# A deformable convolution on one core: images' halves interleaved, no GpSimd sums, one distance tile in two clipped on VectorE

## Chip, core and metric

The kernel runs on one core of one Trainium2 chip. The core has five engines with queues of their own: TensorE (PE in the profile; its weight loads are PEld), VectorE (DVE), ScalarE (ACT), GpSimd (POOL) and SyncE (SP), which here only issues DMAs. The metric is the time of one execution on the device in microseconds. Lower is better. Everything is float32 but the offsets, which are carried as three bf16 parts each.

## What is computed

A network of four convolution layers with residual connections over a batch of 8 images of 32 channels and 128 x 128 pixels: a spectral convolution, a graph convolution, the layer in question (`L2_conv`), and a closing 3 x 3 convolution. The third layer takes the normalised image `x` and computes, per image, three branches that a 1 x 1 convolution fuses:

```python
plain = conv2d(x, conv_w, conv_b)                          # 3 x 3
offx, offy = offset_branch(x, ...), offset_branch(x, ...)  # 9 offsets per pixel each
s = grid_sample_zeros(x, wb + offx, hb)                    # bilinear along one axis only
dscx = einsum('bchwk,ock->bohw', s, dscx_w)                # and dscy, along the other axis
out = conv2d(concat([plain, dscx, dscy]), fus_w)           # then batch norm over the batch
```

Since a sample moves along one axis, a line of 128 pixels with one tap is a product of the line (channels x 128) with a 128 x 128 matrix of hat functions, clip(|distance|, 0, 1), with distance = offset + w - p. (The weights `Z` carry the minus sign, and the line totals `S` supply the 1 of 1 - clip.)

## The kernel before

The work is a sequence of stages, each of which ends with all engines. `depth_conv` computes the two depthwise convolutions for the offsets (`branch_x`, `branch_y`) and the fused plain 3 x 3 convolution (`plain`, in DRAM). `offsets` makes the offsets. `deformable` (from L1427) does the sampling and the fusion, `closing` the rest.

`deformable` has for each image two phases: `a == 0` works on the turned image `xt` (its lines are columns), `a == 1` on the image itself. A phase has `LINES` = 32 steps, and a step takes one line in each of four quarters `q` of the partitions. For one step, `n` in the whole and `m` within the image:

- *Spreads* (PE, L1745): three groups `i` of three taps. For each, two matmuls put the distances of two taps into `ps_a` (for `i == 1` into two banks of `ps_z`), and a third puts those of the third tap into `ps_d`, which is one bank of 128 x 512 and has no second buffer: PE waits for `d_read` before it writes there again.
- *Absolute values*: ScalarE's `distances` (L1614) takes the pair from PSUM into `T`; VectorE's `near` (L1659) takes `ps_d` into the third tile of the group, by an integer AND with 0x7fffffff.
- *Clips*: GpSimd's `hats` (L1576) clips the three tiles of a group in place, 1536 elements per partition, min 1, max 0.
- *`make_z`* (PE, L1770): the line times the weights of all nine taps, into `ps_z`; ScalarE (L1618) and VectorE (L1664) copy it to `Zs`. It waits for ScalarE's read of group 1 and, in turned phases, for `kept`.
- *`apply`* (PE, L1791): nine taps x four quarters, hat times Z, added up in `ps_o`, in three calls of one group each (the first, second and third apply of a step).
- *`read_o`* (VectorE): L1670 in turned phases, to `XO`, which PE turns (`turn`, L1780) and VectorE writes to `YB` (`keep`, L1681); L1674 in the others, where the plain conv in `U` is added.

Everything but apply and `read_o` runs two steps ahead. The order on each engine is written out by hand. PE's is: apply 0, spreads 0 of step m + 2, apply 1, spreads 1, turn of step m - 1, apply 2, spreads 2, `make_z`. VectorE's is: near 0, near 1, keep, read_o, near 2, read_z, and on lines 18 to 25 one line sum (L1686) for the next phase. ScalarE normalises the next phase's image in eight pieces (L1631) on lines 10 to 17. A turned image goes out to DRAM (`uy`) and comes back in the other layout to `YR`; while the next image's turned phase runs, GpSimd adds it to `U` in eight pieces (`finish`, L1584), after which VectorE takes the batch statistics of the piece (L1695) and SP sends it.

Of the kernel before, what the change touches and what calls it, by code (L numbers as in the profile page):

```python
# [896 lines left out]
def depth_conv(nc, sems, x2, xt, GS, wt, hx, hy, up, stx, sty):  # L897
# [6 lines left out]
    with Stage(nc, sems, "dc") as s:  # L904
# [10 lines left out]
        kinds = ((X, "LX", "bx"), (X, "LP", "bp"), (XT, "LY", "by"))  # L915
# [511 lines left out]
def deformable(nc, sems, images, GS, up, off, line, wt, uy, u, st):  # L1427
# [9 lines left out]
    with Stage(nc, sems, "df") as s:  # L1437
# [6 lines left out]
        YB, YR = s.sb("yb", [P, C * W]), s.sb("yr", [P, LINES * W])  # L1444
# [7 lines left out]
        a_full, a_read, d_full, d_read, hat_p = (s.sem(n) for n in ("a_full", "a_read", "d_full", "d_read", "hat_p"))  # L1452
        z_full, zd_read, za_read = s.sem("z_full"), s.sem("zd_read"), s.sem("za_read")
        applied, o_read, turned, kept = (s.sem(n) for n in ("applied", "o_read", "turned", "kept"))
        u_in, uy_out, uy_in, u_out = (s.sem(n) for n in ("u_in", "uy_out", "uy_in", "u_out"))
        summed, counted, shift = s.sem("summed"), s.sem("counted"), s.sem("shift")
        ST = 2 * LINES
# [6 lines left out]
        def images_in_turn(image):  # L1464
            for b in range(B):
                image(b, b % 2, b + 1 < B)

        def ahead(b, m, by):
            return (b, m + by) if m + by < ST else (b + 1, m + by - ST)

        with s.block() as block:
            @block.sync
            def _(sp):
                def load_image(b, a, p):
                    q, e = p % 4, p // 4
                    sp.dma_start(X[a][32 * q:32 * q + 32, 8 * e * W:8 * (e + 1) * W].rearrange("c (j w) -> c j w", w=W),
                                 images[a][b][q][:, 8 * e:8 * e + 8]).then_inc(x_in[a], 16)

                def load_offsets(b, a, c):
# [6 lines left out]
                def spread_past(b, m):  # L1486
                    sp.wait_ge(d_full, 3 * (ST * b + m))

                def send(b, par, c):
                    sp.wait_ge(summed, NCH * b + c + 1)  # L1490
                    r = slice(SC * c * W, SC * (c + 1) * W)
                    sp.dma_start(u[b].rearrange("q o j w -> (q o) (j w)")[:, r],
                                 U[:, par].rearrange("p j w -> p (j w)")[:, r]).then_inc(u_out, 16)

                def load_plain(b, par, c):
                    r = slice(SC * c * W, SC * (c + 1) * W)
                    sp.dma_start(U[:, par].rearrange("p j w -> p (j w)")[:, r], up[b][:, r]).then_inc(u_in, 16)

                def put_turned(b, p):
                    sp.dma_start(uy[b].rearrange("o h w -> h o w")[:, 4 * p:4 * p + 4],  # L1500
                                 YB[:, 4 * W * p:4 * W * (p + 1)].rearrange("p (o w) -> p o w", w=W)).then_inc(uy_out, 16)

                def get_turned(b, p):
                    q, e = p % 4, p // 4
                    sp.dma_start(YR[32 * q:32 * q + 32, 16 * e * W:16 * (e + 1) * W].rearrange("o (j w) -> o j w", w=W),
                                 uy[b].rearrange("o (j q) w -> q o j w", q=4)[q][:, 16 * e:16 * e + 16]).then_inc(uy_in, 16)

                def image(b, par, more):
                    for m in range(1, LINES + 1):
                        spread_past(b, m)  # L1510
                        if b > 0 and m <= 8:
                            if m == 1:
                                sp.wait_ge(z_full, ST * b)
                            for p in (2 * m - 2, 2 * m - 1):
                                load_image(b, 1, p)
                        if b > 1 and m == 5:
                            sp.wait_ge(u_out, 16 * NCH * (b - 1))
                            sp.wait_ge(counted, NCH * (b - 1))
                        c, t = divmod(m - 6, 3)
                        if b > 0 and t == 0 and 0 <= c < NCH:  # L1520
                            send(b - 1, 1 - par, c)
                        c, t = divmod(m - 9, 2)
                        if t == 0 and 0 <= c < NCH:
                            load_plain(b, par, c)
                        if m % SI == 0:
                            load_offsets(b, 1, m // SI - 1)
                    for m in range(LINES + 1, ST + 1):
                        spread_past(b, m)
                        p = 2 * (m - LINES - 1)
                        if more and p < 16:  # L1530
                            if p == 0:
                                sp.wait_ge(z_full, ST * b + LINES)
                            load_image(b + 1, 0, p)
                            load_image(b + 1, 0, p + 1)
                        if m == LINES + 4:
                            sp.wait_ge(kept, LINES * (b + 1))
                        if more:
                            put = [m - LINES - 4]
                            get = [(m - LINES - 15) // 2] if m % 2 else []
                        else:  # L1540
                            put = range(8) if m == LINES + 4 else []
                            get = range(8) if m == LINES + 8 else []
                        for p in put:
                            if 0 <= p < 8:
                                put_turned(b, p)
                        if 0 in get:
                            sp.wait_ge(uy_out, 128 * (b + 1))
                            if b > 0:
                                sp.wait_ge(summed, NCH * b)
                        for p in get:  # L1550
                            if 0 <= p < 8:
                                get_turned(b, p)
                        if more and m % SI == 0:
                            load_offsets(b + 1, 0, (m - LINES) // SI - 1)
# [3 lines left out]
                load_offsets(0, 0, 0)  # L1558
                for p in range(16):
                    load_image(0, 0, p)  # L1560
                for c in range(1, NI):
                    load_offsets(0, 0, c)
                for p in range(16):
                    load_image(0, 1, p)
                images_in_turn(image)
                for c in range(NCH):
                    send(B - 1, (B - 1) % 2, c)
# [3 lines left out]
            def _(g):  # L1571
                def hats(b, m, i):
                    g.wait_ge(a_read, 3 * (ST * b + m) + i + 2)
                    g.wait_ge(d_read, 3 * (ST * b + m) + i + 2)
                    t = T[:, m % 2, 3 * i:3 * i + 3].rearrange("p k n -> p (k n)")
                    g.tensor_scalar(t, t, 1.0, 0.0, ALU.min, ALU.max).then_inc(hat_p, 1)  # L1576

                def finish(b, par, c):
                    r = slice(SC * c * W, SC * (c + 1) * W)
                    if c == 0:  # L1580
                        g.wait_ge(uy_in, 128 * (b + 1))
                    g.wait_ge(o_read, ST * b + LINES + SC * (c + 1) + 1)
# [3 lines left out]
                def image(b, par, more):  # L1586
                    behind = b > 0
                    for m in range(ST):
                        for i in range(3):
                            if more or m + 2 < ST:  # L1590
                                hats(*ahead(b, m, 2), i)
                        c, t = divmod(m - 2, 3)
                        if behind and t == 0 and 0 <= c < NCH:
                            finish(b - 1, 1 - par, c)
                        c, t = divmod(m - 46, 3)
                        if not more and t == 0 and 0 <= c:
                            finish(b, par, c)

                for m in range(2):
                    for i in range(3):  # L1600
                        hats(0, m, i)
                images_in_turn(image)
                for c in range(6, NCH):
                    finish(B - 1, (B - 1) % 2, c)

            @block.scalar
            def _(act):
# [3 lines left out]
                def distances(b, m, i):  # L1611
                    act.wait_ge(a_full, 3 * (ST * b + m) + i + 1)
                    src = ps_z[:, 2:4] if i == 1 else ps_a[:]
                    act.activation(T[:, m % 2, 3 * i:3 * i + 2], src, ACT.Abs).then_inc(a_read, 1)  # L1614

                def read_z(b, m):
                    act.wait_ge(z_full, ST * b + m + 1)
                    act.activation(Zs[:, m % 2, 1:4, :], ps_z[:, 1:4, 0:32 * K9], ACT.Copy).then_inc(za_read, 1)  # L1618
# [393 lines left out]
```

## Time and profile before

| | |
|---|---|
| median of 3 runs | 4535.45 us (4530.43 to 4545.91) |
| the profiled execution: its own time | 4534.85 us |
| its span, first to last instruction | 4533.2 us |
| PE busy | 3639.5 us, 80% |
| PE weight loads busy | 2155.1 us, 48% |
| VectorE busy | 2529.5 us, 56% |
| ScalarE busy | 2648.5 us, 58% |
| GpSimd busy | 2475.7 us, 55% |
| mean granted clock of PE | 0.898 |

Shares are averages over stages that have different limits; `deformable` fills about half of the span. Two kinds of row are used below. A row of groups gives line, engine, operation, output <- inputs with shapes, count, then busy time and mean ns of one, then the idle time before and who ended it. A row of the timeline gives start (us from the start of the span), duration, engine, line, operation, count, and in brackets the idle time before it.

### The profile page before, as it was taken

The numbers are of one execution on the slowest core, as the hardware profiler recorded it, in microseconds if no ns is written. First come the engines' busy times: TensorE is split into PE (matmuls) and PEld (weight loads), VectorE is DVE, ScalarE is ACT, GpSimd is POOL, SyncE is SP. The second block draws the span as 40 slices with busy tenths as digits, with TensorE's granted clock in tenths as the row PEclk, the third lists the DMA queues.
The fourth block names the chain that finished last, engine by engine and source line by source line (L and its number), as shares of the span: only waits on it lengthen the run. The fifth ranks groups of instructions, "written<-read, shape, count | busy, mean of one in ns | idle before, by whom it ended". The sixth has DMA issues, their size and how long they took to land. (4 is left out here: it accounts for less than half of the span.)

```text
span 4533.2 us, 143240 instructions
## 1 busy us (share of the span) xinstructions
PE 3639.5 (80%) x59682; PEld 2155.1 (48%) x59682; DVE 2529.5 (56%) x5104; ACT 2648.5 (58%) x2951; POOL 2475.7 (55%) x1851
## 2 busy tenths in 40 slices
PE   6866448533999965569999999999999999999488
PEld 5765445322333332236655555555555555555222
DVE  5302636543333324447776776767777667776455
ACT  5600004332222224469989889898898988988442
POOL 0000210011000003369999999999999999999600
PEclk9955659855999987779999999999999999999799
DMA  3265649998877865531112121122211212111585
GB/s 95 59 132 124 191 104 255 236 332 225 227 218 210 226 199 168 168 72 56 39 53 59 55 60 41 53 57 56 60 39 55 57 54 60 39 57 42 125 213 128
DMA packets 675524, 532.85 MB, mean 118 GB/s; under 512 B 39434, under 2 KB 600714, under 8 KB 667050
## 3 DMA queue, kind: packets, MB, share of 16 engines
q1 hardware_dynamic: 556444, 386.26, 33.4%
q10 hardware_dynamic: 108560, 105.02, 7.5%
q0 software_dynamic: 9984, 33.56, 2.3%
q8 instruction: 441, 7.23, 0.7%
q14 instruction: 95, 0.78, 0.1%
HBM read 338.51 MB, written 186.19 MB: 116 GB/s over the span
## 5 line engine op out<-in xcount | busy, mean ns | idle before, releaser
L1576 POOL TENSOR_SCALAR df_t<-df_t 128x1536 f32<-128x1536 f32 x1536 | 2225.2, 1806 | 51.2 <-ACT df_t L1614 51.0
L1791 PE MATMUL df_o<-df_t,df_zs 128*32 128x128 f32 x36864 | 1326.2, 277 | 121.1 <-POOL df_t L1576 87.9
L1659 DVE TENSOR_SCALAR df_t<-df_d 128x512 int32<-128x512 int32 x1536 | 1062.3, 692 | 551.8 <-PE df_d L1745 548.8
L1614 ACT ACTIVATE df_t<-df_a 128x1024 f32<-128x1024 f32 x1024 | 1051.4, 1027 | 241.7 <-PE df_a L1745 238.5
L1791 PEld LDWEIGHTS df_o<-df_t,df_zs 128*32 128x32 f32 x36864 | 916.1, 110 | 568.3 <-POOL df_t L1576 265.3
L1745 PE MATMUL df_d<-df_ix,net_sel 11*128 11x512 bf16 x1536 | 593.1, 386 | 1.0 <-DVE df_t L1659 0.9
L1614 ACT ACTIVATE df_t<-df_z 128x1024 f32<-128x1024 f32 x512 | 525.2, 1026 | 60.9 <-PE df_z L1745 24.7
L1618 ACT ACTIVATE df_zs<-df_z 128x864 f32<-128x864 f32 x512 | 453.2, 885 | 2.0 <-PE df_z L1770 2.0
L1745 PE MATMUL df_a<-df_ix,net_sel 11*128 11x512 bf16 x2048 | 398.8, 386 | 37.5 <-DMA df_ix<-offset 37.4
L1770 PE MATMUL df_z<-net_Z,df_x 32*128 32x288 f32 x4096 | 392.8, 427 | 17.9 <-ACT df_x L1631 9.9
L1093 POOL CAST of_parts<-of_t_o 128x512 bf16<-128x512 f32 x64 | 40.1, 626 | 646.4 <-ACT of_t_o L1063 646.4
L797 POOL DMA_DIRECT2D x_2t<-r_xt x32 | 28.2, 887 | 408.6 <-ACT r_xt L826 392.9
L1664 DVE COPY df_zs<-df_z 128x288 f32<-128x288 f32 x512 | 230.7, 450 | 26.2 <-PE df_z L1770 24.5
L975 PE MATMUL dc_c<-dc_x,net_LX 128*64 128x512 f32 x768 | 189.0, 624 | 55.3 <-DVE dc_xt L949 55.3
L461 ACT ACTIVATE iv_z<-iv_z 128x512 f32<-128x512 f32 x32 | 19.1, 597 | 346.9 <-PE iv_z L420 346.9
L1077 PE MATMUL of_f<-of_hi,net_PW 128*128 128x512 f32 x256 | 128.2, 665 | 109.3 <-ACT of_hi L1058 109.3
L1745 PEld LDWEIGHTS df_a<-df_ix,net_sel 11*128 11x128 bf16 x2048 | 96.4, 91 | 238.7 <-issue 173.7
L954 DVE BATCH_NORM_STATS2 net_sty<-dc_o 128x512 f32 x64 | 44.4, 694 | 284.5 <-ACT dc_o L992 284.5
L1745 PE MATMUL df_z<-df_ix,net_sel 11*128 11x512 bf16 x1024 | 199.4, 386 | 2.5 <-ACT df_zs L1618 0.6
L1313 PE MATMUL cl_c<-cl_xb,net_L 128*32 128x512 f32 x768 | 186.4, 642 | 14.7 <-ACT cl_xb L1183 14.7
L1770 PEld LDWEIGHTS df_z<-net_Z,df_x 32*128 32x128 f32 x4096 | 172.6, 184 | 53.4 <-ACT df_t L1614 25.4
L1313 PE MATMUL cl_c<-cl_xa,net_L 128*32 128x512 f32 x768 | 187.3, 645 | 3.4 <-DVE cl_xa L1253 3.4
(228 smaller groups left out, 4731.5 us busy)
## 6 DMA issues: line engine op xcount, KB each, us to landing
gc_x<-x SPq DMA_DIRECT2D x240, 128.0 KB, 4.8
dc_x<-x SPq DMA_DIRECT2D x240, 128.0 KB, 3.2
dc_xt<-x_2t SPq DMA_DIRECT2D x240, 128.0 KB, 4.6
fw_x<-in_x SPq DMA_DIRECT2D x32, 512.0 KB, 6.8
iv_x<-in_x SPq DMA_DIRECT2D x64, 256.0 KB, 4.7
x<-iv_x POOLq DMA_DIRECT2D x64, 256.0 KB, 4.9
y<-gc_o ACTq DMA_DIRECT2D x64, 256.0 KB, 5.8
r_y<-y SPq DMA_DIRECT2D x8, 2048.0 KB, 14.2
```

Source lines behind the costliest of these rows:

```text
L954: v.bn_stats(st[:, bass.ds(n, 1), :].rearrange("p a s -> p (a s)"), O[:, (j - 1) % 2, m]).then_inc(counted, 1)
L975: mm = pe.matmul(bank[64 * t:64 * t + 64, :], wt[w_][:, d, :], t_[:, k, t:R2:2, d:d + W], start=(d == 0), stop=(d == 2))
L1077: mm = pe.matmul(ps_f[c % 4][:], wt["PW"][:, m, :], HI[:, k, m, 512 * c:512 * c + 512], start=(m == 0), stop=(m == 1))
L1313: mm = pe.matmul(bank[r, :], wt["L4"][:, x, r], t[:, b % 2, k:k + 4, x:x + W], start=(x == 0), stop=(x == 2))
L1576: g.tensor_scalar(t, t, 1.0, 0.0, ALU.min, ALU.max).then_inc(hat_p, 1)
L1614: act.activation(T[:, m % 2, 3 * i:3 * i + 2], src, ACT.Abs).then_inc(a_read, 1)
L1618: act.activation(Zs[:, m % 2, 1:4, :], ps_z[:, 1:4, 0:32 * K9], ACT.Copy).then_inc(za_read, 1)
L1659: v.tensor_scalar(T[:, m % 2, 3 * i + 2].bitcast(I32), ps_d[:].bitcast(I32), 0x7fffffff, None, ALU.bitwise_and).then_inc(d_read, 1)
L1664: v.tensor_copy(Zs[:, m % 2, 0, :], ps_z[:, 0, 0:32 * K9]).then_inc(zd_read, 1)
L1745: return pe.matmul(out, wt["sel"][r, slot, :], ixv[r, :, P * j:P * j + P], start=True, stop=True)
L1770: mm = pe.matmul(ps_z[:, q, 0:32 * K9], X[a][r, P * j:P * j + P], wt["Z"][r, a, :], start=True, stop=True)
L1791: mm = pe.matmul(ps_o[32 * q:32 * q + 32, 0:P], Zs[:, m % 2, q, 32 * k:32 * k + 32], T[:, m % 2, 3 * i + x, P * q:P * q + P], start=(k == ...
```

## The change

Three things in `deformable`, and one before it that the first needs.

1. The phases are put in the order (0, turned), (1, turned), (0, not turned), (2, turned), (1, not turned) and so on to (7, not turned). So a turned image has come back from DRAM into `U` itself before the phase that adds to it begins.
2. GpSimd's `finish` is gone. The plain conv is computed from the turned image in `depth_conv`, loaded into `UT`, and added when `ps_o` is read in a turned phase. Sends and statistics follow `read_o` directly, inside the phase: statistics on lines 5, 9, ... 29 and on line 1 of the next phase.
3. In every odd step, the third distance tile of group 2 gets its absolute value in place in PSUM, VectorE waits for that, clips it from PSUM into `T`, and only then signals `d_read`. GpSimd's clip of that group takes 1024 elements, and apply 2 of that step waits for `d_read` too.

SP's loads and stores are placed anew in its queue, with the same sizes and counts. The loads of the second phase's image no longer stand ahead of the loop.

```diff
-        kinds = ((X, "LX", "bx"), (X, "LP", "bp"), (XT, "LY", "by"))
+        kinds = ((X, "LX", "bx"), (XT, "LP", "bp"), (XT, "LY", "by"))
...
+        phases = [(0, 0)] + [(b + 1 - a, a) for b in range(B - 1) for a in range(2)] + [(B - 1, 1)]
+        ST = LINES * len(phases)
...
             def _(g):
-                def hats(b, m, i):
-                    g.wait_ge(a_read, 3 * (ST * b + m) + i + 2)
-                    g.wait_ge(d_read, 3 * (ST * b + m) + i + 2)
-                    t = T[:, m % 2, 3 * i:3 * i + 3].rearrange("p k n -> p (k n)")
-                    g.tensor_scalar(t, t, 1.0, 0.0, ALU.min, ALU.max).then_inc(hat_p, 1)
-
-                def finish(b, par, c):
-                    r = slice(SC * c * W, SC * (c + 1) * W)
-                    if c == 0:
-                        g.wait_ge(uy_in, 128 * (b + 1))
-                    g.wait_ge(o_read, ST * b + LINES + SC * (c + 1) + 1)
-                    ur = U[:, par].rearrange("p j w -> p (j w)")[:, r]
-                    g.tensor_tensor(ur, ur, YR[:, r], ALU.add).then_inc(summed, 1)
...
+                for n in range(ST):
                     for i in range(3):
+                        g.wait_ge(a_read, 3 * n + i + 2)
+                        near = 2 if i == 2 and n % 2 else 3
+                        if near == 3:
+                            g.wait_ge(d_read, 3 * n + i + 2)
+                        t = T[:, n % 2, 3 * i:3 * i + near].rearrange("p k n -> p (k n)")
+                        g.tensor_scalar(t, t, 1.0, 0.0, ALU.min, ALU.max).then_inc(hat_p, 1)
...
+                def near(n, i):
+                    v.wait_ge(d_full, 3 * n + i + 1)
+                    if i == 2 and n % 2:
+                        v.tensor_scalar(ps_d[:].bitcast(I32), ps_d[:].bitcast(I32), 0x7fffffff, None,
+                                        ALU.bitwise_and).then_inc(d_abs, 1)
+                        v.wait_ge(d_abs, n // 2 + 1)
+                        v.tensor_scalar(T[:, n % 2, 3 * i + 2], ps_d[:], 1.0, 0.0, ALU.min, ALU.max).then_inc(d_read, 1)
+                    else:
+                        v.tensor_scalar(T[:, n % 2, 3 * i + 2].bitcast(I32), ps_d[:].bitcast(I32), 0x7fffffff, None,
+                                        ALU.bitwise_and).then_inc(d_read, 1)
...
                     if a == 0:
-                        v.tensor_scalar(XO[:, m % 2], ps_o[:, 0:P], S[:, 0, j:j + 1], None, ALU.add).then_inc(o_read, 1)
+                        if j % (LINES // 2) == 0:
+                            v.wait_ge(ut_in[2 * j // LINES], 8 * NCH * (b + 1))
+                        v.scalar_tensor_tensor(out=XO[:, n % 2], in0=ps_o[:, 0:P], scalar=S[:, t % 2, j:j + 1], in1=UT[:, j],
+                                               op0=ALU.add, op1=ALU.add).then_inc(o_read, 1)
...
+                    c, r = divmod(j - 5, SC)
+                    if r == 0 and c >= 0 and phases[t][1] == 1:
+                        stats(t, c)
+                    if j == 1 and t and phases[t - 1][1] == 1:
+                        stats(t - 1, NCH - 1)
...
                     pe.wait_ge(hat_p, 3 * n + i + 1)
+                    if i == 2 and n % 2:
+                        pe.wait_ge(d_read, 3 * n + 4)
```

## Rows read from the trace of the kernel before

**Rows 1.** The page, first line: the span.

```profile
span 4533.2 us, 143240 instructions
```

**Rows 2.** The windows view, middle of `deformable`: busy us per engine, clock, DMA share, GB/s.

```profile
2400.00:3600.00 1200.00, 1129.13 (x24202) 681.13 (x24198) 849.50 (x1584) 1059.93 (x1150) 1200.00 (x845) 1.00 0.19 54
```

**Rows 3.** The timeline of POOL alone, 2596 to 2625 us.

```profile
2596.56 12.94 POOL L1576 TENSOR_SCALAR df_t<-df_t 128x1536 f32<-128x1536 f32 x9
2609.44 1.31 POOL L1584 TENSOR_TENSOR df_u<-df_u,df_yr 128x512 f32<-128x512 f32 x1
```

**Rows 4.** Groups by line in `deformable`.

```profile
L1584 POOL TENSOR_TENSOR df_u<-df_u,df_yr 128x512 f32<-128x512 f32 x64 | 108.1, 1727 | 0.0
...
L1686 DVE TENSOR_REDUCE df_r<-df_x 128x4 f32<-128x512 f32 x112 | 75.7, 676 | 0.0
...
L1695 DVE BATCH_NORM_STATS2 net_stf<-df_u 128x6 f32<-128x512 f32 x64 | 43.8, 684 | 1.1 <-POOL df_u L1584 1.1
```

**Rows 5.** The timeline: first applies of steps 0, 1, 32, 64 and 509.

```profile
1976.46 1.51 PE L1791 MATMUL df_o<-df_t,df_zs 128*32 128x128 f32 x24 [0.28 <-DVE df_s L1691]
...
1982.03 0.86 PE L1791 MATMUL df_o<-df_t,df_zs 128*32 128x128 f32 x24
...
2114.77 0.86 PE L1791 MATMUL df_o<-df_t,df_zs 128*32 128x128 f32 x24
...
2248.85 0.86 PE L1791 MATMUL df_o<-df_t,df_zs 128*32 128x128 f32 x24
...
4235.19 0.86 PE L1791 MATMUL df_o<-df_t,df_zs 128*32 128x128 f32 x24 [1.09 <-POOL df_t L1576]
```

**Rows 6.** The timeline of a turned step, from its third apply to the next step's.

```profile
3239.88 0.86 PE L1791 MATMUL df_o<-df_t,df_zs 128*32 128x128 f32 x24
...
3240.68 0.39 PE L1745 MATMUL df_d<-df_ix,net_sel 11*128 11x512 bf16 x1
...
3240.81 0.35 DVE L1670 TENSOR_SCALAR df_xo<-df_o,df_s 128x128 f32<-128x128 f32 x1
...
3241.14 0.69 DVE L1659 TENSOR_SCALAR df_t<-df_d 128x512 int32<-128x512 int32 x1
...
3241.74 0.45 DVE L1664 COPY df_zs<-df_z 128x288 f32<-128x288 f32 x1
...
3242.28 0.39 PE L1745 MATMUL df_d<-df_ix,net_sel 11*128 11x512 bf16 x1
...
3244.06 0.86 PE L1791 MATMUL df_o<-df_t,df_zs 128*32 128x128 f32 x24
```

**Rows 7.** The timeline of a step that isn't turned, likewise.

```profile
2197.14 0.86 PE L1791 MATMUL df_o<-df_t,df_zs 128*32 128x128 f32 x24
...
2198.42 0.69 DVE L1659 TENSOR_SCALAR df_t<-df_d 128x512 int32<-128x512 int32 x1
...
2199.73 0.39 PE L1745 MATMUL df_d<-df_ix,net_sel 11*128 11x512 bf16 x1
...
2201.25 0.86 PE L1791 MATMUL df_o<-df_t,df_zs 128*32 128x128 f32 x24
```

**Rows 8.** The timeline of VectorE in the next stage: operations that each wait for the last.

```profile
4255.41 0.16 DVE L552 TENSOR_TENSOR nf_dev<-nf_ag,nf_cs 128x1 f32<-128x1 f32 x1
4255.60 0.16 DVE L554 TENSOR_TENSOR nf_dev<-nf_dev 128x1 f32<-128x1 f32 x1
```

**Rows 9.** The timeline: first applies two steps apart, while ScalarE normalises.

```profile
2028.64 0.86 PE L1791 MATMUL df_o<-df_t,df_zs 128*32 128x128 f32 x24
...
2037.58 0.86 PE L1791 MATMUL df_o<-df_t,df_zs 128*32 128x128 f32 x24
```

**Rows 10.** The timeline: the last read of `ps_o` and the next stage's first operation.

```profile
4247.48 0.35 DVE L1674 SCALAR_TENSOR_TENSOR df_u<-df_o,df_s,df_u 128x128 f32<-128x128 f32 x1 [3.94 <-PE df_o L1791]
...
4252.65 1.89 DVE L548 BATCH_NORM_AGGREGATE nf_ag<-net_stf 128x2 f32<-128x384 f32 x1 [1.75 <-PEq L1471]
```

**Rows 11.** The view of line 975, `depth_conv`'s matmuls: what its engine waited for.

```profile
  DVE dc_xt L949: 55.3, 8
```

More of the change, by code:

```diff
@@ L1462, in deformable, with phase_of, turned_rows @@
         ixv = IX[:].rearrange("r (q p) -> r q p", q=4)
[L1464 to L1469, printed above, removed]
+        def phase_of(n):
+            return phases[n // LINES] if 0 <= n < ST else (None, None)
+        def turned_rows(b):
+            return U[:, 1].rearrange("p j w -> p (j w)") if b == 0 else YB[:]
         with s.block() as block:
@@ L1508, in image, with phase @@
-                def image(b, par, more):
+                    sp.dma_start(U[32 * q:32 * q + 32, b % 2, 16 * e:16 * e + 16],
+                                 uy[b].rearrange("o (j q) w -> q o j w", q=4)[q][:, 16 * e:16 * e + 16]).then_inc(u_in, 16)
+                def phase(t):
+                    b, a = phases[t]
+                    before = phases[t - 1] if t else (None, None)
                     for m in range(1, LINES + 1):
[L1510 to L1513, printed above, removed]
+                        spread_past(LINES * t + m)
+                        if t + 1 < len(phases) and m <= 8:
+                            if m == 1 and t:
+                                sp.wait_ge(z_full, LINES * t)
@@ L1514, in image @@
                             for p in (2 * m - 2, 2 * m - 1):
[L1515 to L1554, printed above, removed]
@@ L1565, in _ @@
-                images_in_turn(image)
+                    load_offsets(0, c)
                 for c in range(NCH):
-                    send(B - 1, (B - 1) % 2, c)
+                    load_plain(0, c)
+                for t in range(len(phases)):
+                    phase(t)
                 sp.wait_ge(u_out, 16 * NCH * B)
@@ L1632, in normalise @@
                                    scale=GS[:, 1, b:b + 1]).then_inc(xn, 1)
-                def image(b, par, more):
-                    for m in range(ST):
-                        a, j = divmod(m, LINES)
-                        if more or m + 2 < ST:
-                            ahead_of(*ahead(b, m, 2))
-                        if 10 <= j < 18 and (more or a == 0):
-                            normalise(*((b, 1) if a == 0 else (b + 1, 0)), j - 10)
                 for i in range(3):
-                    distances(0, 0, i)
@@ L1644, in _ @@
-                normalise(0, 0, 0)
-                read_z(0, 0)
-                ahead_of(0, 1)
+                    distances(0, i)
+                normalise(0, 0)
+                read_z(0)
+                ahead_of(1)
                 for p in range(1, 8):
-                    normalise(0, 0, p)
-                images_in_turn(image)
+                    normalise(0, p)
+                for n in range(ST):
+                    t, j = divmod(n, LINES)
+                    if n + 2 < ST:
+                        ahead_of(n + 2)
+                    if 10 <= j < 18 and t + 1 < len(phases):
+                        normalise(t + 1, j - 10)
@@ L1698, in image @@
-                def image(b, par, more):
-                    behind = b > 0
-                    for m in range(ST):
-                        a, j = divmod(m, LINES)
-                        nb, na = (b, 1) if a == 0 else (b + 1, 0)
-                        if more or m + 2 < ST:
-                            near(*ahead(b, m, 2), 0)
-                        if j == TJ and (more or a == 0):
-                            read_s(nb, na)
-                        if more or m + 2 < ST:
-                            near(*ahead(b, m, 2), 1)
-                        if 1 <= m <= LINES:
-                            keep(b, m - 1)
-                        read_o(b, par, m)
-                        if more or m + 2 < ST:
-                            near(*ahead(b, m, 2), 2)
-                            read_z(*ahead(b, m, 2))
-                        if more or a == 0:
-                            if 18 <= j < 26:
-                                line_sums(nb, na, j - 18)
-                        c, t = divmod(m - 4, 3)
-                        if behind and t == 0 and 0 <= c < NCH:
-                            stats(b - 1, 1 - par, c)
-                        c, t = divmod(m - 48, 3)
-                        if not more and t == 0 and 0 <= c:
-                            stats(b, par, c)
@@ new lines, in _ @@
+                for p in range(8):
+                    line_sums(0, p)
+                read_s(0)
+                for n in range(ST):
+                    t, j = divmod(n, LINES)
+                    more = t + 1 < len(phases)
+                    if n + 2 < ST:
+                        near(n + 2, 0)
+                    if j == TJ and more:
+                        read_s(t + 1)
+                    if n + 2 < ST:
+                        near(n + 2, 1)
+                    if phase_of(n - 1)[1] == 0:
+                        keep(n - 1)
+                    read_o(n)
+                    if n + 2 < ST:
+                        near(n + 2, 2)
+                        read_z(n + 2)
+                    if 18 <= j < 26 and more:
+                        line_sums(t + 1, j - 18)
+                    c, r = divmod(j - 5, SC)
[3 more added lines that the diff above has]
+                        stats(t - 1, NCH - 1)
@@ L1794, in apply @@
                         mm.then_inc(applied, 1)
-                def image(b, par, more):
-                    for m in range(ST):
-                        a, j = divmod(m, LINES)
-                        nb, na = (b, 1) if a == 0 else (b + 1, 0)
-                        totals = j == TJ and (more or a == 0)
-                        for i in range(3):
-                            apply(b, m, i)
-                            if i == 0 and totals:
-                                pe.wait_ge(zd_read, ST * b + m + 3)
-                                line_totals(nb, na)
-                            if i == 1 and totals:
-                                pe.wait_ge(s_read, 2 * nb + na + 1)
-                            if more or m + 2 < ST:
-                                spreads(*ahead(b, m, 2), i)
-                            if i == 1 and 1 <= m <= LINES:
-                                turn(b, m)
-                            if more or m + 2 < ST:
-                                if i == 2:
-                                    if 1 <= m <= LINES:
-                                        pe.wait_ge(kept, LINES * b + m)
-                                    make_z(*ahead(b, m, 2))
@@ L1818, in _ @@
                 pe.wait_ge(lined, 48)
-                for m in range(2):
+                for n in range(2):
                     for i in range(3):
-                        spreads(0, m, i)
-                    if m == 0:
+                        spreads(n, i)
+                    if n == 0:
                         pe.wait_ge(xn, 1)
-                    make_z(0, m)
+                    make_z(n)
                 pe.wait_ge(zd_read, 3)
-                line_totals(0, 0)
+                line_totals(0)
@@ L1827, in _ @@
                 pe.wait_ge(s_read, 1)
-                images_in_turn(image)
+                for n in range(ST):
+                    t, j = divmod(n, LINES)
+                    totals = j == TJ and t + 1 < len(phases)
+                    b, a = phase_of(n - 1)
+                    for i in range(3):
+                        apply(n, i)
+                        if i == 0 and totals:
+                            pe.wait_ge(zd_read, n + 3)
+                            line_totals(t + 1)
+                        if i == 1 and totals:
+                            pe.wait_ge(s_read, t + 2)
+                        if n + 2 < ST:
+                            spreads(n + 2, i)
+                        if i == 1 and a == 0:
+                            turn(n - 1)
+                    if n + 2 < ST:
+                        if a == 0:
+                            pe.wait_ge(kept, LINES * b + (n - 1) % LINES + 1)
+                        make_z(n + 2)
```

223 lines of the change are left out of this document (112 added, 111 removed).

## The prediction

> **What bounds the kernel now.** The page's engine rows and slices come first: PE is busy for 80% of the 4533.2 us span [rows 1], but the last third before the end shows POOL at nine tenths and more in every slice, so I read that stretch alone. It is `deformable`, from about 1950 to 4251 us. The windows view of its middle gives POOL 1200.00 of 1200.00 us busy, PE 1129, ACT 1060, DVE 850, DMA 19%, clock 1.00 [rows 2]. POOL is full; PE has 6% left, and ACT and DVE more. The timeline shows what POOL's pace is: nine clips take from 2596.56 to 2609.44, that is 1.43 us each, with no idle time before any [rows 3]. Three clips a step are 4.29 us. To these come 64 sums, eight an image [rows 4].
>
> A full POOL is only half the answer, since PE runs close behind. The stretch in which POOL is not the limit is the first image: it has no sums behind it, and POOL starts with work in hand. There I read the distance between the first applies of steps. The first phase (turned lines) goes from step 1 at 1982.03 to step 32 at 2114.77: 132.7 us for 31 steps, 136.9 for 32. The second phase (not turned) goes on to 2248.85: 134.1 us [rows 5]. POOL's pace would be 32 x 4.29 = 137.3, and 147.3 with eight sums at 1.25. So a second chain, PE with ACT and DVE, needs 136.9 and 134.1 us a phase where POOL is not in the way, and all that POOL can give back ends there. Steps are counted from 0 here, 32 a phase, 512 in all: from step 0 at 1976.46 to step 509 at 4235.19 it is 2258.7 us, and step 0 itself takes 5.57 against 4.18 of a turned step in full swing, 1.4 more [rows 5, 6].
>
> **The change, part by part.**
>
> *Clips on GpSimd.* In every second step the third clip has 1024 elements where it had 1536, and the 64 sums go. The trace has no clip of 1024: its bounds are 0.95 us (in proportion) and 1.43 (no gain). POOL then needs between (5 x 1.43 + 0.95)/2 = 4.05 and 4.29 us a step, 129.7 to 137.3 us a phase. Both lie below what the chain of the next parts needs (143.3 and 139.3), so either way POOL stops being the bound, and the price does not enter the sum. I take 0.98, near the proportional end.
>
> *The plain conv.* Turning it into the other layout costs nothing: in `depth_conv` a third of the same matmuls reads the other tile, and PE already waits there for VectorE's second tile, 55.3 us in all [rows 11]. Its add moves into the read of the turned half, which becomes an operation of the kind that the other half had, and both kinds take 0.35 us [rows 6, 10]. Loads, sends and turned rows keep their sizes and counts; by the code SP issues each at least four steps ahead of its use, and DMA is at 19% [rows 2]. Its new wait, for the plain conv in the first and the middle line of a turned phase, is for loads issued a phase before.
>
> *The third distance tile of odd steps.* This is the cost. VectorE now makes |d| in PSUM, waits for itself, and clips into SBUF; only then may PE write the next distances into the only bank `ps_d`. Who queues behind: on VectorE the read of Z, the line sums or statistics, the next distance; on PE the next `d` spread, and with it the second apply and all else.
>
> Take a turned step in which POOL was not the limit [rows 6]. Third apply at 3239.88; `d` spread 3240.68; VectorE's pass starts at 3241.14, 1.26 after that apply, because it waits for `read_o`; PE's next `d` spread goes at 3242.28 (+2.40). Now the two passes: a pass is 0.69 [rows 6]; the trace shows no VectorE operation that waits for its own neighbour in this stage, but the tiny ones of the next do, 0.19 from start to start at 0.16 long, so the wait costs 0.03 [rows 8]. The trace has no VectorE write into PSUM either. Below, its price is 0.60, the distance at which the copy of Z follows a pass (3241.14 to 3241.74) [rows 6]; above, reading and writing one bank might not overlap at all, 0.69 + 0.55 (512 elements once more, by the 1.08 ns an element between the 512-element pass at 0.69 and the 288-element copy at 0.45 [rows 6]) = 1.24. I take 0.69. The second pass ends at 1.26 + 0.69 + 0.03 + 0.69 = 2.67, the spread follows 0.06 later at 2.73 instead of 2.40: **0.33 us late**. Each `d` spread leads to the next through a pass (0.39 + 0.06 + 0.69 + 0.06 = 1.20), so nothing behind it has slack to absorb that.
>
> In a step that is not turned the third apply is at 2197.14, the pass at 2198.42 (+1.28), the next `d` spread at 2199.73 (+2.59), later, since `make_z` waits for ACT [rows 7]. Same passes: ready at 2.75, **0.16 us late**.
>
> A rule speaks to the price of the wait. The Trainium skill (VectorE: DVE Perf Modes, The DRAIN you can't avoid) says that the next VectorE instruction cannot start before the pipe is empty, and that a semaphore between two costs nothing extra. The trace disagrees about the first half: the copy follows at 0.60, before the pass's 0.69 are over [rows 6]. By the rule's second half alone the second pass would follow at 0.60 too.
>
> *Line sums and statistics.* On an odd step they stand between the read of Z and the next distance. Third apply + 1.26 + 0.72 + 0.60 = 2.58 for the read of Z, + 0.36 = 2.94, + 0.59 (0.45 and 0.68, less the 0.09 by which neighbours overlap [rows 4, 6]) = 3.53; the next distance then ends at 4.22, and the spread behind it goes at 4.28, where the delayed chain wants 2.73 + 1.20 = 3.93: another 0.35. On even steps the room suffices (base phases show it). Turned phases have sums on odd lines 19, 21, 23, 25 and one statistic at line 1: 5 x 0.35 = 1.8. In phases that are not turned, where the statistics now all stand on odd lines 5 to 29, the wait of `make_z` for ACT absorbs some (I let it take 0.13 of each): five statistics alone and two sums alone at 0.22, two lines with both at 0.83: 3.2.
>
> *Steps with a normalise.* In eight steps a phase ACT is the path: 2028.64 to 2037.58 is 8.94 for two steps, against 8.36 [rows 6, 9]. I let half of their four odd delays vanish: 0.7 turned, 0.6 not (all of it, the delay being small).
>
> **Sum.** Turned phase: 136.9 + 16 x 0.33 - 0.7 + 1.8 = 143.3 (before 147.3 with sums behind). Not turned: 134.1 + 16 x 0.16 - 0.6 + 3.2 = 139.3 (before 137.3). The gain of the sums is largely paid back, and phases without sums get slower. Eight turned and seven others, and the last, up to its 29th step and without normalise, totals and line sums (29 x 4.115, a step of [rows 7], + 14 x 0.16 + 7 x 0.22 = 123.0), and 1.0 for the start: 2245.5, against 2258.7: -13.2. At the end: from 4235.19 to the last read's end at 4247.83 it is 12.6 now, paced by POOL; then 4.1 + 2.9 + 2.9 = 9.9 (a last full step, then two without spreads: three applies of 0.80, a read of 0.35, handovers): -2.7. Statistics and the last send follow the last read at once and not two sums: 4252.65 comes after 4.8 us now [rows 10], then 3.0: -1.8. Together -17.7. The profiled execution took 4534.85, 0.6 below the median of 4535.45, so no shift: 4534.85 - 17.7 = **4517 us**.
>
> **The rivals.**
> 1. *The second pass is hidden.* If PE did not need `ps_d` back so soon, the chain's own 136.9 and 134.1 would stand: 8 x 136.9 + 7 x 134.1 + 119.3 + 1.4 = 2154.6, POOL still below: -104 and -4.5, 4426. Against it: the spread at 2.40 waits only 0.3 behind today's pass.
> 2. *VectorE starts the second pass at once*, at 0.60: 0.12 less on about 208 odd steps (14 a turned phase, 12 in the others), -25: 4492. It is what the rule above would give, read as I read it; the 0.03 of the tiny operations is weak evidence for long ones.
> 3. *Slower: the pass inside PSUM is longer than a pass into SBUF.* Place: the same wait for `ps_d`. Each 0.1 us is 21 us; from 0.085 us on the gain is gone, at the full 0.55 the time is 4517 + 114 = 4631. For it: no row shows such a write. Against: reading PSUM instead of SBUF costs tiny operations nothing visible (0.16 both).
> 4. *No change.* The small delays that I could not place (parity of normalise steps, sums on both tiles) eat 8 to 17 us more: 4525 to 4535.
>
> **How the numbers follow.** Forecast 0.50, hidden pass 0.09, immediate pass 0.10, longer pass 0.16, no change 0.15. A measurement here tells 0.3%, 13.6 us, from nothing. The forecast's own range is 4500 to 4532, two thirds of it beyond 0.3% faster: 0.35, rest same. Faster 0.35 + 0.09 + 0.10 = 0.54; same 0.15 + 0.13, slower 0.16 and a rest of 0.02: 0.28 and 0.18. The range leaves out the hidden pass and the worse half of the longer one: 4475 to 4570.
>
> **What would show it.** In the profile after: POOL idle in every step; VectorE's two passes 0.72 apart and 0.69 long; phases of about 143 and 139 us, and odd steps longer than even ones by 0.2 to 0.3; PE's `d` spread waiting for the second pass, once in two steps; the statistics right behind the last read. The prediction is wrong if the pass in PSUM has another length, if odd steps are no longer than even ones, or if POOL's clips stay back to back.

## The result, and the profile after

The changed kernel takes 4514.58 us (median of 15 runs, 4505.57 to 4523.58), the kernel before 4533.08 in the same comparison (15 runs). The ratio is 0.9958, 95% interval 0.9948 to 0.9967: 0.4% faster. The forecast was 4517, against a median of before of 4535.45; the gain forecast was 18, the gain measured 18.5 us.

The page and the windows view of the middle of `deformable`, same columns as [rows 1, 2]:

```profile
span 4512.0 us, 143450 instructions
```

```profile
2400.00:3600.00 1200.00, 1180.06 (x24376) 711.68 (x24370) 947.97 (x1744) 1066.50 (x1158) 1117.13 (x817) 1.00 0.19 54
```

POOL has dropped from 1200 to 1117 us: it isn't full any more. PE has risen from 1129 to 1180, but not to 1200, and VectorE from 850 to 948. If no engine is full, something else sets the pace. The timeline of an odd line of a turned phase shows what it is (VectorE and PE's `d` spreads, from the third apply on, as in [rows 6]):

```profile
2419.51 0.86 PE L1760 MATMUL df_o<-df_t,df_zs 128*32 128x128 f32 x24
...
2420.78 0.70 DVE L1625 TENSOR_SCALAR df_d<-df_d 128x512 int32<-128x512 int32 x1
...
2421.51 0.69 DVE L1628 TENSOR_SCALAR df_t<-df_d 128x512 f32<-128x512 f32 x1
2422.12 0.45 DVE L1635 COPY df_zs<-df_z 128x288 f32<-128x288 f32 x1
2422.26 0.09 PEld L1714 LDWEIGHTS df_d<-df_ix,net_sel 11*128 11x128 bf16 x1 [0.25 <-DVE df_t L1628]
2422.26 0.38 PE L1714 MATMUL df_d<-df_ix,net_sel 11*128 11x512 bf16 x1
```

The first pass starts 1.27 after the apply, the second 0.73 after the first, and PE's `d` spread goes at +2.75, where it went at +2.40 before. The bracket names the releaser: the second pass, L1628. The view of that line counts 88 such waits, 11 in each of the eight turned phases. In a step that is not turned the third apply is at 2401.80, and the spread at 2404.56, +2.76 against +2.59 in [rows 7]:

```profile
2401.80 0.86 PE L1760 MATMUL df_o<-df_t,df_zs 128*32 128x128 f32 x24
...
2403.07 0.70 DVE L1625 TENSOR_SCALAR df_d<-df_d 128x512 int32<-128x512 int32 x1
...
2403.81 0.69 DVE L1628 TENSOR_SCALAR df_t<-df_d 128x512 f32<-128x512 f32 x1
...
2404.56 0.39 PE L1714 MATMUL df_d<-df_ix,net_sel 11*128 11x512 bf16 x1
```

First applies of steps 0, 64, 96, 128 and 509, in the timeline of PE (those of before: [rows 5]):

```profile
1975.94 1.51 PE L1760 MATMUL df_o<-df_t,df_zs 128*32 128x128 f32 x24 [0.28 <-DVE df_s L1667]
...
2263.85 0.86 PE L1760 MATMUL df_o<-df_t,df_zs 128*32 128x128 f32 x24
...
2403.59 0.86 PE L1760 MATMUL df_o<-df_t,df_zs 128*32 128x128 f32 x24
...
2546.29 0.86 PE L1760 MATMUL df_o<-df_t,df_zs 128*32 128x128 f32 x24
...
4221.64 0.86 PE L1760 MATMUL df_o<-df_t,df_zs 128*32 128x128 f32 x24
```

Steps 64 to 95 are a phase that isn't turned, 139.7 us; 96 to 127 are a turned one, 142.7. Within a turned phase, the timeline has 4.50 us from first apply to first apply behind an odd line and 4.19 behind an even one; in the other phases it is 4.28 and 4.12. The 509 steps take 2245.7 us, 13.0 less than before. The end, in VectorE's timeline:

```profile
4230.85 0.35 DVE L1649 SCALAR_TENSOR_TENSOR df_u<-df_o,df_s,df_u 128x128 f32<-128x128 f32 x1 [2.49 <-PE df_o L1760]
4231.23 0.69 DVE L1672 BATCH_NORM_STATS2 net_stf<-df_u 128x6 f32<-128x512 f32 x1
4233.70 1.89 DVE L548 BATCH_NORM_AGGREGATE nf_ag<-net_stf 128x2 f32<-128x384 f32 x1 [1.77 <-PEq L1472]
```

From step 509 to the next stage it is 12.1 us, against 17.5 [rows 5, 10]: another 5.4. The loop starts 0.5 us earlier, and what follows it is 2.3 us shorter (4512.0 - 4233.7 against 4533.2 - 4252.65). Together 21.2 us of span, for the two profiled executions (4534.85 and 4513.68 us); the medians are 18.5 apart. The last two terms are scatter as far as can be seen: in the seven kernels with the new order of phases the loop starts between 1970.6 and 1975.9 us, and what follows `deformable` takes 277.6 to 280.5, with the same code in both places.

### The profile page after: what moved, and what is told of

It reads as the page before. It is cut to its first block and busy times, and to the rows that moved or that the text cites. A ratio compares the mean times of both kernels' runs of the same rounds, so it can differ in the third digit from the quotient of the medians.

```text
span 4512.0 us, 143450 instructions
## 1 busy us (share of the span) xinstructions
PE 3715.3 (82%) x59682; PEld 2199.9 (49%) x59682; DVE 2696.6 (60%) x5360; ACT 2648.7 (59%) x2951; POOL 2300.5 (51%) x1787
## 5 line engine op out<-in xcount | busy, mean ns | idle before, releaser
L1571 POOL TENSOR_SCALAR df_t<-df_t 128x1536 f32<-128x1536 f32 (+1 forms) x1536 | 2103.2, 1397 | 203.6 <-ACT df_t L1581 144.0
L1630 DVE TENSOR_SCALAR df_t<-df_d 128x512 int32<-128x512 int32 x1280 | 883.5, 690 | 419.8 <-PE df_d L1714 409.0
```

The source lines that it names most:

```text
L1630: v.tensor_scalar(T[:, n % 2, 3 * i + 2].bitcast(I32), ps_d[:].bitcast(I32), 0x7fffffff, None, ALU.bitwise_and).then_inc(d_read, 1)
```

## The experiments

They ran in two groups. The ratio of each is to the kernel before in its own group: 4533.93 us for the first four, 4532.76 us for the last three.

### Full clips: the change without its third part

```diff
-                        near = 2 if i == 2 and n % 2 else 3
+                        near = 3
...
-                    if i == 2 and n % 2:
-                        v.tensor_scalar(ps_d[:].bitcast(I32), ps_d[:].bitcast(I32), 0x7fffffff, None,
-                                        ALU.bitwise_and).then_inc(d_abs, 1)
-                        v.wait_ge(d_abs, n // 2 + 1)
-                        v.tensor_scalar(T[:, n % 2, 3 * i + 2], ps_d[:], 1.0, 0.0, ALU.min, ALU.max).then_inc(d_read, 1)
-                    else:
...
-                    if i == 2 and n % 2:
-                        pe.wait_ge(d_read, 3 * n + 4)
```

> The changed kernel without its third part: VectorE makes one pass on every distance tile, GpSimd clips all 1536 elements in every group. Theory (the two passes cost more on the path through ps_d than they relieve GpSimd): GpSimd is the bound again at 4.29 us a step, phases take 137.3 us each after the first two, steps are equal, the time is 4450 to 4465, faster than both kernels. Rival (the relief of GpSimd by the two passes is what made the changed kernel faster): the time rises above 4515. Second rival (the order of phases and the sums gave nothing): about 4533.

Measured: 4453.67 us, ratio to before 0.9835 (0.9818 to 0.9853). The windows view and POOL's group in the same stretch:

```profile
2400.00:3600.00 1200.00, 1172.61 (x25014) 712.14 (x25015) 884.77 (x1659) 1092.16 (x1190) 1200.00 (x839) 1.00 0.19 53
```

```profile
L1571 POOL TENSOR_SCALAR df_t<-df_t 128x1536 f32<-128x1536 f32 x839 | 1201.7, 1717 | 0.0
```

POOL is full again and idles 0.0 us, and yet this kernel is 61 us faster than the changed one, as expected. A full GpSimd at 4.29 us a step is better than a GpSimd with room and a delay in every second step.

### Two passes in the old order: the third part alone

In the kernel before, with its sums:

```diff
+                    near = 2 if i == 2 and m % 2 else 3
+                    if near == 3:
...
+                    if i == 2 and m % 2:
+                        v.tensor_scalar(ps_d[:].bitcast(I32), ps_d[:].bitcast(I32), 0x7fffffff, None,
+                                        ALU.bitwise_and).then_inc(d_abs, 1)
+                        v.wait_ge(d_abs, (ST * b + m) // 2 + 1)
+                        v.tensor_scalar(T[:, m % 2, 3 * i + 2], ps_d[:], 1.0, 0.0, ALU.min, ALU.max).then_inc(d_read, 1)
...
+                    if i == 2 and m % 2:
+                        pe.wait_ge(d_read, 3 * n + 4)
```

> The kernel before with the third part alone: old order, GpSimd still sums, two passes on the third tile of odd steps. Theory: GpSimd with its sums needs some 140 us a turned phase and is no longer the bound, the path through ps_d is, as in the changed kernel: 4505 to 4520, so removing the sums is worth nothing beside the two passes but at the very end. Rival (the removed sums are what made it faster): 4533 or slower, since the two passes are then a cost without the gain.

Measured: 4518.93 us, ratio 0.9964 (0.9953 to 0.9975), inside the expected range. First applies of steps 64, 96 and 128:

```profile
2257.13 0.86 PE L1801 MATMUL df_o<-df_t,df_zs 128*32 128x128 f32 x24
...
2401.80 0.86 PE L1801 MATMUL df_o<-df_t,df_zs 128*32 128x128 f32 x24
...
2539.23 0.86 PE L1801 MATMUL df_o<-df_t,df_zs 128*32 128x128 f32 x24
```

A turned phase takes 144.7 us, one that isn't 137.4 (in this order statistics stand in the turned phase): 282.1 for the two, where the changed kernel takes 282.4. The whole loop up to step 509 takes 2244.2 us here and 2245.7 in the changed kernel. So with the two passes in place, taking 64 sums off GpSimd was worth nothing in the loop. What is left is the end: 16.5 us from step 509 to the next stage here, 12.1 in the changed kernel. The four versions side by side: before 4533; order and sums alone 4454 (-80); two passes alone 4519 (-15); both 4515 (-18.5).

### One pass on odd steps: the price of the pass in PSUM

```diff
-                        v.tensor_scalar(ps_d[:].bitcast(I32), ps_d[:].bitcast(I32), 0x7fffffff, None,
-                                        ALU.bitwise_and).then_inc(d_abs, 1)
-                        v.wait_ge(d_abs, n // 2 + 1)
```

> The changed kernel with the pass inside PSUM left out: on odd steps VectorE makes only the clip from PSUM (the absolute value of that tile is left out, everything else stays). Theory: this is the price of the second pass alone. Odd delays vanish, even the 0.35 of line sums and statistics; phases take 136.9 and 134.1 us, the time is 4420 to 4435. Rival (the delay of odd steps comes from elsewhere, such as the statistics in the phase, the added wait of apply or the reordered loads): it stays above 4480.

Measured: 4428.33 us, ratio 0.9769 (0.9754 to 0.9784). First applies of steps 64, 96 and 128:

```profile
2249.18 0.86 PE L1757 MATMUL df_o<-df_t,df_zs 128*32 128x128 f32 x24
...
2383.88 0.86 PE L1757 MATMUL df_o<-df_t,df_zs 128*32 128x128 f32 x24
...
2520.73 0.86 PE L1757 MATMUL df_o<-df_t,df_zs 128*32 128x128 f32 x24
```

This kernel leaves out the absolute value of that tile, so it computes something else and only serves to price the pass. The phases take 134.7 and 136.9 us, close to the floor read from the first image of before (134.1 and 136.9). The pass costs 86 us in all. Statistics, order of loads and the added wait of apply 2 are all still there. By themselves they cost nothing in turned phases and 0.6 us in the others: the steps behind lines 21 and 25, which carry a line sum and a statistic each, take 4.41 us where the rest take 4.12.

### Line sums and statistics on even lines

```diff
-                    if 18 <= j < 26 and more:
-                        line_sums(t + 1, j - 18)
-                    c, r = divmod(j - 5, SC)
+                    if 12 <= j < 28 and j % 2 == 0 and more:
+                        line_sums(t + 1, (j - 12) // 2)
+                    c, r = divmod(j - 4, SC)
...
-                    if j == 1 and t and phases[t - 1][1] == 1:
+                    if j == 0 and t and phases[t - 1][1] == 1:
```

> The changed kernel with line sums on even lines 12 to 26 and statistics on lines 4, 8 to 28 and line 0, so that none stands behind the two passes. Theory: a step with a sum or a statistic on an odd line costs 0.2 to 0.4 us more, lines with both 0.6 more, 4.5 us in two phases: 35 us less in all, 4475 to 4490. Rival (VectorE's work counts in sum, wherever it stands): within 5 us of 4514.

Measured: 4484.83 us, ratio 0.9888 (0.9870 to 0.9906): 30 us less than the changed kernel, with the same work on every engine. 35 less were expected. First applies of steps 64, 96 and 128:

```profile
2259.18 0.86 PE L1760 MATMUL df_o<-df_t,df_zs 128*32 128x128 f32 x24
...
2397.47 0.86 PE L1760 MATMUL df_o<-df_t,df_zs 128*32 128x128 f32 x24
...
2538.27 0.86 PE L1760 MATMUL df_o<-df_t,df_zs 128*32 128x128 f32 x24
```

138.3 and 140.8 us, against 139.7 and 142.7: 3.3 us for a pair of phases where 4.5 was expected. Moving them costs something too. In phases that are not turned, lines 12, 16, 20 and 24 now carry a line sum and a statistic each, and the next two steps take 0.43 us more together (4.41 and 4.65 behind line 12, where 4.32 and 4.31 are usual; 4.41 and 4.42 behind line 20, where 4.12 and 4.28 are). Four times that is 1.7 us a phase.

### The clip taken from SBUF instead of PSUM

```diff
+                    v.tensor_scalar(T[:, n % 2, 3 * i + 2].bitcast(I32), ps_d[:].bitcast(I32), 0x7fffffff, None,
+                                    ALU.bitwise_and).then_inc(d_read, 1)
                     if i == 2 and n % 2:
...
+                        v.wait_ge(d_read, 3 * n + 4)
+                        v.tensor_scalar(T[:, n % 2, 3 * i + 2], T[:, n % 2, 3 * i + 2], 1.0, 0.0, ALU.min, ALU.max).then_inc(d_abs, 1)
...
-                        pe.wait_ge(d_read, 3 * n + 4)
+                        pe.wait_ge(d_abs, n // 2 + 1)
```

> The changed kernel, but on odd steps VectorE takes the absolute value from PSUM into the tile in SBUF as elsewhere, signals d_read at once, and only then clips the tile in SBUF; apply 2 waits for that clip. VectorE still makes two passes. Theory (only the hold of ps_d costs, VectorE's time does not): the next d spread is on time, odd delays vanish as when the pass is left out, 4425 to 4445. Rival (two float32 operations in SBUF, VectorE's clip and GpSimd's, hold each other up, and VectorE is late for what is behind it): VectorE's clips show 1 us and more or GpSimd's get longer, and the time is above 4480.

Measured: 4626.21 us, ratio 1.0212 (1.0191 to 1.0232). The 4425 to 4445 of the theory were missed by 180 us; the rival came in, and this is the slowest version of all. The view of VectorE's clip (ns: minimum, median, maximum), and an odd line in the timeline of VectorE and PE, and in POOL's the clip that runs when VectorE's begins and the next one:

```profile
L1628 DVE TENSOR_SCALAR df_t<-df_t x256: 426/1179/1734, 1966.2 to 4336.2; 128x512 f32<-128x512 f32 x128
```

```profile
2419.30 0.86 PE L1757 MATMUL df_o<-df_t,df_zs 128*32 128x128 f32 x24
...
2420.58 0.69 DVE L1624 TENSOR_SCALAR df_t<-df_d 128x512 int32<-128x512 int32 x1
2421.30 1.27 DVE L1628 TENSOR_SCALAR df_t<-df_t 128x512 f32<-128x512 f32 x1
...
2421.89 0.39 PE L1711 MATMUL df_d<-df_ix,net_sel 11*128 11x512 bf16 x1
...
2422.49 0.44 DVE L1632 COPY df_zs<-df_z 128x288 f32<-128x288 f32 x1
2422.86 0.67 DVE L1624 TENSOR_SCALAR df_t<-df_d 128x512 int32<-128x512 int32 x1
...
2423.58 0.09 PEld L1711 LDWEIGHTS df_d<-df_ix,net_sel 11*128 11x128 bf16 x1 [0.49 <-DVE df_t L1624]
```

```profile
2420.82 1.47 POOL L1571 TENSOR_SCALAR df_t<-df_t 128x1536 f32<-128x1536 f32 x1
...
2422.25 1.21 POOL L1571 TENSOR_SCALAR df_t<-df_t 128x1024 f32<-128x1024 f32 x1
```

`ps_d` is indeed free after one pass: the next `d` spread goes at 2421.89, 2.59 after the third apply, as it did before the change. But the clip, which can take 0.43 us, has a median of 1.18, VectorE is late for the distance after that, and the second `d` spread (2423.58) waits for VectorE.

The length of the clip follows GpSimd. In 254 of 256 cases it ends 0.28 us after the end of the GpSimd clip that was running when it began, whether that leaves 0.20 or 1.45 us to wait; here GpSimd's ends at 2422.29 and VectorE's at 2422.57. And GpSimd is held in turn: its next clip, of 1024 elements, takes 1.21 us (median) in the 242 cases where the two overlap, and 1.04 in the other 14. The SBUF page of the Trainium skill (SBUF — State Buffer, Who interferes with whom) says that VectorE in its two-port mode, which a `tensor_scalar` can enter, and GpSimd share one pair of ports, that whoever issues first has it for the whole instruction, and that the other blocks. The trace agrees in the 0.28 us above; that it is the ports isn't shown by a run of its own.

So this kernel does not part the two costs of the pass, the hold of `ps_d` and VectorE's own time: it removes the first and makes the second longer. What a second pass of 0.69 us would cost with `ps_d` free is open.

### Two passes in every step

```diff
-                        near = 2 if i == 2 and n % 2 else 3
+                        near = 2 if i == 2 else 3
...
-                    if i == 2 and n % 2:
+                    if i == 2:
...
-                        v.wait_ge(d_abs, n // 2 + 1)
+                        v.wait_ge(d_abs, n + 1)
```

(apply 2 waits for `d_read` in every step, too)

> The changed kernel with two passes on the third tile of every step, not every second. Theory (each such step is 0.32 us late in turned phases and 0.17 in the others, 0.2 to 0.4 more with a line sum behind it, and nothing in steps with a normalise): twelve more delayed steps a phase and four more sums: 5.2 and 2.8 us, 64 us in all: 4570 to 4590. Rival (part of the relief of GpSimd still counts): below 4540.

Measured: 4580.06 us, ratio 1.0106 (1.0089 to 1.0124). With twice the passes, 65 us came on top, as expected. The relief of GpSimd doubled too, and bought nothing. The parts fit less well than the sum: phases take 147.5 and 143.8 us, 4.8 and 4.1 more than in the changed kernel, where 5.2 and 2.8 were expected.

### Two passes only while ScalarE normalises

```diff
-                        near = 2 if i == 2 and n % 2 else 3
+                        near = 2 if i == 2 and n % 2 and 13 <= n % LINES <= 19 else 3
...
-                    if i == 2 and n % 2:
+                    if i == 2 and n % 2 and 13 <= n % LINES <= 19:
```

(the same condition at the wait of apply 2, and `d_abs` counted to match)

> Two passes on the third tile only in four steps a phase, lines 13, 15, 17 and 19, which are made while ScalarE normalises and where the changed kernel's trace shows no delay; GpSimd clips all 1536 elements elsewhere. Theory: GpSimd needs 4 x 0.4 us less a phase than with full clips everywhere, 135.6 against 137.3, and turned phases end at their own 136.9: 10 us or so below the 4454 of full clips: 4436 to 4450. Rival (the delays return now that steps there follow GpSimd's pace): 4454 or more.

Measured: 4434.55 us, ratio 0.9783 (0.9765 to 0.9801), the best version that computes everything: 80 us below the changed kernel, 98 below the one before, and 1.5 below the range expected. The windows view:

```profile
2400.00:3600.00 1200.00, 1191.06 (x25297) 731.77 (x25294) 919.80 (x1714) 1108.25 (x1202) 1197.01 (x849) 1.00 0.19 54
```

Now POOL (1197) and PE (1191) are both nearly full. Phases take 136.9 us turned and 135.0 not turned, and the time is 6 us above that of the version that leaves the pass out.

## Why the prediction was right

*POOL stops being the bound, the other chain becomes it.* Right, and the step that carries the rest. The 128x1024 clip was put at 0.98 us and takes 1.04; the sum did not need it.

*Two passes hold `ps_d`.* Right in place and size: the spread is 0.35 and 0.17 us late, for the 0.33 and 0.16 of the forecast, and the step behind it is longer by 0.31 and 0.16. The pass in PSUM takes 0.70, not longer than into SBUF, and the second starts 0.73 behind it (0.72). That ends rival 3, a longer pass. It also ends rival 2, a start at 0.60: the Trainium skill (VectorE: DVE Perf Modes, The DRAIN you can't avoid) says that a semaphore between two VectorE instructions costs nothing extra, and here it costs 0.12. The second pass, which waits for its neighbour, starts after the neighbour's end (0.73 behind a start, for a length of 0.70); the copy of Z, which doesn't, starts before it (2421.51 to 2422.12, 0.61 for a length of 0.69).

*Line sums and statistics on odd lines.* Right in mechanism and size. In the timeline of the changed kernel the step behind a turned odd line with one of them takes 4.87 where the others take 4.50, 0.37 more for the 0.35 of the forecast. In the other phases it is 4.49 and, with both, 5.09, where 4.28 is usual: 0.21 and 0.81 for 0.22 and 0.83. Added up over the lines that have them, this is 1.9 and 3.1 a phase, 5.0 for the pair, as in the forecast. The experiment took back only 3.3, since the even lines cost 1.7 of their own (see there).

*Normalise.* The forecast let half of the odd delay vanish in turned phases; all of it does. The steps behind lines 11, 13, 15 and 17 take what they take without the pass (4.35 and 4.34), which is 0.7 us a phase less than forecast. For example, here the second pass is over at 2456.96 and the spread goes at 2457.22, 0.26 later, with no wait for the pass:

```profile
2455.53 0.70 DVE L1625 TENSOR_SCALAR df_d<-df_d 128x512 int32<-128x512 int32 x1
...
2456.27 0.69 DVE L1628 TENSOR_SCALAR df_t<-df_d 128x512 f32<-128x512 f32 x1
2456.42 0.86 PE L1760 MATMUL df_o<-df_t,df_zs 128*32 128x128 f32 x24
2456.88 0.45 DVE L1635 COPY df_zs<-df_z 128x288 f32<-128x288 f32 x1
2457.22 0.09 PEld L1714 LDWEIGHTS df_d<-df_ix,net_sel 11*128 11x128 bf16 x1
```

*A term that was missing.* On line 28 PE's matmul of the line totals waits for the read of Z, which on line 27 stands behind the two passes. PE's idle time before it, in the view of its line, after:

```profile
  DVE df_zs L1635: 20.8, 30
```

The 30 are two records, of the weight load and of the matmul, for each of 15 phases. The weight load waits 0.83 us on average, where it waited 0.20 before. With that the step of line 28 takes 5.40 and 5.19 us (turned and not), against 4.69 and 4.65 in the kernel without the pass: 0.71 and 0.54 more, of which 0.31 and 0.16 are the usual odd delay. So 0.4 us a phase were missing from the sum.

The phases came out at 142.7 and 139.7 us for 143.3 and 139.3. The loop's 2245.7 for the 2245.5 of the forecast is therefore partly luck: turned phases are 0.6 too long in the sum and the others 0.4 too short, the first phase and the last stretch are short by 1.1 and 0.4, and these cancel.

*The end.* -5.4 for the -4.5 forecast. The 2.3 us after `deformable` and the 0.5 before the loop were not forecast; they lie within what kernels with the same code there show.

*Rivals.* "The second pass is hidden" was priced at 4426; the kernel without the pass takes 4428. That is what the change would give if the cost weren't there, and it bears out the floor that the whole sum is built on. "No change" and "longer pass" didn't come in.

What the prediction did not say, though its numbers held it: with phases of 137.3 under a full GpSimd and 143.3 and 139.3 with two passes, parts 1 and 2 alone had to be better than all three. The comparison was in the sum and was used only to forecast the whole.

## What to carry to other kernels

When an engine is full, read what the next chain needs in a stretch where that engine happens not to bind (here the first image), and price the relief only down to there. Work given to an engine with 30% of idle time isn't free if a single buffer is held for it; ask who waits for that buffer, and what stands behind the instruction in its queue. Compare each part of a change with the whole: here parts 1 and 2 alone were worth four times the whole (80 us against 18.5), and part 3 was seen to pay only in the four steps of a phase where a third engine, ScalarE, set the pace.

## What the runs showed of the hardware

- A VectorE pass of 128x512 from PSUM into the same PSUM bank takes 0.70 us, into SBUF 0.69.
- A VectorE instruction that waits for the one before it by a semaphore starts 0.73 us after a pass of 0.70 has started; without the wait it is 0.61 after one of 0.69.
- GpSimd's clip of 128x1024 float32 is 1.04 us long in the changed kernel, that of 128x1536 1.47: 512 elements a partition fewer save 0.43, where a length in proportion to the elements would save 0.49.
- A float32 clip of 128x512 within SBUF takes VectorE from 0.43 to 1.73 us, median 1.18, beside a busy GpSimd: in 254 of 256 cases it ended 0.28 us after the GpSimd clip that was running when it began. The clip from PSUM takes 0.69 in every case.
- GpSimd's clip of 128x1024 takes 1.21 us (median) when VectorE's clip within SBUF overlaps it, and 1.04 in the changed kernel, where VectorE clips from PSUM.
